# One root for two normalisations, gathers awaited by pairs, turns by halves and a store in two parts, at the layer borders of a four-layer decoder

### Which function is being tuned?

```python
def _layernorm(x, axis=-1, eps=1e-05):
    m = jnp.mean(x, axis=axis, keepdims=True)
    v = jnp.var(x, axis=axis, keepdims=True)
    return (x - m) / jnp.sqrt(v + eps)
...
def _L1_attn_ref(x, gamma, beta, Wq, Wkv, Wo):      # step a1
    mu = jnp.mean(x, axis=-1, keepdims=True)
    var = jnp.var(x, axis=-1, keepdims=True)
    xn = (x - mu) / jnp.sqrt(var + 1e-05) * gamma + beta
...
def _L2_ffn_ref(x, gate_w, w1, w2):                 # step f2: 16 experts, top 1
    dispatch = jnp.einsum('sec,sd->ecd', sec_mask.astype(tokens.dtype), tokens)
    h = jax.nn.gelu(jnp.einsum('ecd,edf->ecf', dispatch, w1))
    expert_out = jnp.einsum('ecf,efd->ecd', h, w2)
    out = jnp.einsum('sec,ecd->sd', combine_weights.astype(tokens.dtype), expert_out)
...
def _L3_attn_ref(x, W_in, b_in, W_g, b_g, W_out, b_out):   # step a3: gated scan
    gate = jax.nn.sigmoid(jnp.einsum('bsc,cd->bsd', combined, W_g) + b_g)
    new = g * state + (1.0 - g) * si                # one step of the scan
    out = jnp.einsum('bsc,cd->bsd', jnp.concatenate([embed, states], axis=-1), W_out) + b_out
...
def _L3_ffn_ref(x, wg, we):                         # step f3: 128 experts, top 2
    yb = jnp.einsum('ecd,edf->ecf', buf.reshape(E, C, d), we).reshape(E * C, d)
    y = (g1 * v1)[:, None] * yb[idx1] + (g2 * v2)[:, None] * yb[idx2]
...
x = x + _L1_attn_ref(_layernorm(x, axis=-1), L1_attn_gamma, L1_attn_beta, ...)
...
x = x + _L3_ffn_ref(_layernorm(x, axis=-1), L3_ffn_wg, L3_ffn_we)
```

### Which lines change?

- The two roots of a1 become one: 1/sqrt(v(1 + eps) + eps^2).
- TensorE turns four tiles when four are normalised, and the other four when all are, in a0, a1, a2, a3 and x3.
- After f2 the gathers are awaited in four pairs of tiles, and the statistics of a3 are taken tile by tile right behind each tile's update. The statistics of a3 as a block of their own go.
- After f3 the second gather is awaited in pairs, and the output leaves in two transfers of four tiles.
- The products for lambda and one copy of a row of biases (`gain_rows`), which stood between f1 and the normalisation of a2, go ahead of f1.
- In the scan the output's last products come before the value weights of x3, not after them.
- Some semaphores are shared (`x0_lines`, `a2_bias` go).

```diff
             for t in range(NT):
                 if t == 0:
-                    pe.wait_ge(s["h_ready"], NT * LN[name] + NT - 1)
-                elif t == NT - 1:
+                    pe.wait_ge(s["h_ready"], NT * LN[name] + (4 if name in BY_HALVES else NT - 1))
+                elif t == (4 if name in BY_HALVES else NT - 1):
                     pe.wait_ge(s["h_ready"], NT * LN[name] + NT)
                 mm = pe.transpose(PS[:, t // 4, (t % 4) * P:(t % 4 + 1) * P], H[:, t, :], ident)
...
-                pe.wait_ge(s["attn3_loaded"], 16)
-                value_weights("x3")
                 pe.wait_ge(s["g_states"], 1)
                 for c in range(2):
                     pe.matmul(PS[:, c, :], states[:, P * c:P * c + P], wouts_wide, start=False, stop=True).then_inc(s["g_out"], 1)
+                pe.wait_ge(s["attn3_loaded"], 16)
+                value_weights("x3")
...
-                pool.tensor_tensor(var, v, eps_col[:, 0:n], ALU.add)
+                if name == "a1":
+                    pool.tensor_scalar(var, v, 1.0 + EPS, EPS * EPS, ALU.mult, ALU.add)
+                else:
+                    pool.tensor_tensor(var, v, eps_col[:, 0:n], ALU.add)
                 pool.drain()
-                last = pool.tensor_tensor(r, var, half, ALU.pow)
-                if name == "a1":
-                    for a, b, op in ((r, r, ALU.mult), (var, v, ALU.mult), (var, eps_col[:, 0:n], ALU.add), (var, half, ALU.pow)):
-                        pool.drain()
-                        pool.tensor_tensor(var, a, b, op)
-                    pool.drain()
-                    last = pool.tensor_tensor(r, r, var, ALU.mult)
-                last.then_inc(s["ln_rstd_ready"], n)
+                pool.tensor_tensor(r, var, half, ALU.pow).then_inc(s["ln_rstd_ready"], n)
...
             # VectorE, routed2
                 for t in range(NT):
-                    if t % 4 == 0:
-                        dve.wait_ge(s[("gathered0", "gathered1")[t // 4]], 16 * NT // 2)
+                    if t % 2 == 0:
+                        dve.wait_ge(gathered[t // 2], 32)
                     dve.scalar_tensor_tensor(X[:, t], got[:, 0, t], stat[:, 7, t:t + 1], X[:, t], ALU.mult, ALU.add)
+                    tile_statistics("a3", t, t)
+                for t in range(NT):
+                    tile_norm("a3", t, t)
...
             # VectorE, routed3
-                for i in range(2):
-                    dve.wait_ge(s[("gathered0", "gathered1")[i]], 16 * NT // 2 + 16 * NT)
-                    for t in range(NT):
-                        dve.scalar_tensor_tensor(X[:, t], got[:, i, t], stat[:, 3 + i, t:t + 1], X[:, t], ALU.mult, ALU.add)
-                    dve.drain()
+                dve.wait_ge(s["c_loaded"], 16 + 16 * NT)
+                for t in range(NT):
+                    dve.scalar_tensor_tensor(X[:, t], got[:, 0, t], stat[:, 3, t:t + 1], X[:, t], ALU.mult, ALU.add)
+                dve.drain()
+                for t in range(NT):
+                    if t % 2 == 0:
+                        dve.wait_ge(gathered[t // 2], 64)
+                    last = dve.scalar_tensor_tensor(X[:, t], got[:, 1, t], stat[:, 4, t:t + 1], X[:, t], ALU.mult, ALU.add)
+                    if t % 4 == 3:
+                        last.then_inc(s["x_final"], 1)
...
-            experts("f1")
             pairs = W["a2_lambda"].rearrange("p (i j d) -> p i j d", i=2, j=2)
...
-            dve.tensor_copy(gain_rows, W["a2_lnb"].unsqueeze(1).broadcast_to([P, 8, 16])).then_inc(s["a2_bias"], 1)
+            dve.tensor_copy(gain_rows, W["a2_lnb"].unsqueeze(1).broadcast_to([P, 8, 16])).then_inc(s["lam_in"], 1)
+            experts("f1")
             layernorm("a2", lambda h: half_added(1, h))
...
-            layernorm("a3")
             gated_scan()
...
-            sp.wait_ge(s["x_final"], 1)
-            sp.dma_start(out.rearrange("(t p) d -> p t d", p=P), X[:]).then_inc(s["stored"], 16)
-            sp.wait_ge(s["stored"], 16)
+            for h in range(2):
+                sp.wait_ge(s["x_final"], h + 1)
+                sp.dma_start(out.rearrange("(t p) d -> p t d", p=P)[:, 4 * h:4 * h + 4], X[:, 4 * h:4 * h + 4]).then_inc(s["stored"], 16)
+            sp.wait_ge(s["stored"], 32)
```

More of the change, by code:

```diff
@@ L70 @@
 LN = {n: k for k, n in enumerate(ORDER)}
+BY_HALVES = ("a0", "a1", "a2", "a3", "x3")
 FOLLOWING = dict(zip(ORDER, ORDER[1:]))
@@ L264, in decoder_program @@
         names = """x_loaded loaded rest_loaded attn1_loaded attn3_loaded zeroed zero_stored ln_stats_ready ln_rstd_ready h_ready ht_product ht_ready p_rope p_added
-            p_staged p_hs p_scores p_taken p_probs vsrc_ready scores_ready probs_ready shifted w_q_staged w_k_staged w_av a2_made a2_copied a2_bias a2_biased sum_ready normalised squared diff_sum spread_staged spread_turned turned
+            p_staged p_hs p_scores p_taken p_probs vsrc_ready scores_ready probs_ready shifted w_q_staged w_k_staged w_av a2_made a2_copied a2_biased sum_ready normalised squared diff_sum spread_staged spread_turned turned
             turned_copied qk_ready v_ready v_staged v_cleared av_ready o_ready ot_staged wo_own_ready y_ready y_added q_wide q_wide_staged off_ready
-            x0_residual x0_lines x0_split lines_ready d_source d_kv d_kv_staged d_distance d_abs d_hat d_keys d_values d_spread_copied d_products d_scores
+            x0_residual x0_split lines_ready d_source d_kv d_kv_staged d_distance d_abs d_hat d_keys d_values d_spread_copied d_products d_scores
             d_shifted d_exps d_weights d_spread d_weighed d_summed b_unit_ready b_qk_read b_staged b_v_ready b_v_staged b_wv b_wv_staged b_context b_context_staged b_scores
@@ L271, in decoder_program @@
             g_sig g_states g_out e_mask e_rank e_slots e_scattered e_turned e_copied e_out e_ocopied e_wloaded x_final stored routing_logits routing_shift
-            routing_exp gathered0 gathered1"""
+            routing_exp"""
         s = {n: sem(n) for n in names.split()}
@@ L275, in decoder_program @@
         ring_loaded = [sem(f"ring_loaded{i}") for i in range(RING2)]
+        gathered = [sem(f"gathered{i}") for i in range(NT // 2)]
         z_loaded = [sem(f"z_loaded{i}") for i in range(2)]
@@ L350, in _ @@
                 sp.dma_start(w2buf[:, b], dram["w2"][RING2 + b]).then_inc(ring_loaded[b], 16)
-            for h in range(2):
-                sp.wait_ge(s[("gathered0", "gathered1")[h]], 16 * NT // 2)
+            for pair in range(NT // 2):
+                sp.wait_ge(gathered[pair], 32)
             sp.dma_start(pack["attn3"], dram["attn3"]).then_inc(s["attn3_loaded"], 16)
@@ L414, in sampling_rows @@
                 pe.matmul(PS[0:NQ, 5, 2 * P:2 * P + 1], point_row, ident[:, 0:1], start=True, stop=True)
-                pe.matmul(PS[:, 5, 0:P], W["ones"], kv_bias[:, 0], start=True, stop=True).then_inc(s["x0_lines"], 1)
+                pe.matmul(PS[:, 5, 0:P], W["ones"], kv_bias[:, 0], start=True, stop=True).then_inc(s["off_ready"], 1)
             def sampling_queries(i):
@@ L523, in centre_values @@
                 pe.matmul(PS[:, 7, P:2 * P], o_feat[:], centring, start=True, stop=True).then_inc(s["a2_made"], 1)
-                pe.wait_ge(s["a2_bias"], 1)
+                pe.wait_ge(s["lam_in"], 2)
                 pe.matmul(PS[:, 6, 2 * P:3 * P], o_tok[:], ident[:, 0:1].broadcast_to([P, P]), start=True, stop=True).then_inc(s["a2_made"], 1)
@@ L1599, in gather @@
                     pool.indirect_dma_start(dst[:, t], None, src, bass.IndirectOffsetOnAxis(ap=slot_i[:, index, t:t + 1], axis=0),
-                                            bounds_check=n_rows - 1, oob_is_err=False).then_inc(s[done[2 * t // NT]], 16)
+                                            bounds_check=n_rows - 1, oob_is_err=False).then_inc(done[t // 2], 16)
             def routed2():
@@ L1611, in routed2 @@
                     pool.wait_ge(s[("c_stored0", "c_stored1")[h]], 16)
-                gather(got[:, 0], outs2, 0, SLOTS2, ("gathered0", "gathered1"))
+                gather(got[:, 0], outs2, 0, SLOTS2, gathered)
             def routed3():
@@ L1619, in routed3 @@
                     pool.wait_ge(e_stored[b], 16 * NC // BUF3)
-                for i in range(2):
-                    gather(got[:, i], outs3, 2 * i, SLOTS3, ("gathered%d" % i,) * 2)
+                gather(got[:, 0], outs3, 0, SLOTS3, [s["c_loaded"]] * (NT // 2))
+                gather(got[:, 1], outs3, 2, SLOTS3, gathered)
             pool.memset(minus_half[:], -0.5)
@@ L2019, in sampling_rows @@
             def sampling_rows():
-                dve.wait_ge(s["x0_lines"], 1)
+                dve.wait_ge(s["off_ready"], 1)
                 dve.tensor_copy(point_base[0:NQ], PS[0:NQ, 5, 2 * P:2 * P + 1])
@@ L2039, in offset_positions @@
                 y, _, _ = places(a, b)
-                dve.wait_ge(s["off_ready"], i + 1)
+                dve.wait_ge(s["off_ready"], i + 2)
                 dve.scalar_tensor_tensor(by_query(y), by_query(PS[0:NQ, OFFSET_BANK[i]]), point_base[0:NQ],
@@ L2407, in _ @@
```

(2 more changed lines are left out.)

### What did one profiled run look like?

One profiled execution on the slowest core, in us unless ns is written; L12 is line 12 of the kernel. 1 busy time (PEld: TensorE's weight loads), 2 busy tenths in 40 slices (PEclk: granted clock), 3 DMA queues, 4 the chain that ended last, 5 costly groups with the idle time before them and its releaser, 6 DMA issues.

```text
span 980.7 us, 20103 instructions
## 1 busy us (share of the span) xinstructions
PE 688.8 (70%) x7947; PEld 492.4 (50%) x7947; DVE 547.6 (56%) x1238; ACT 325.7 (33%) x617; POOL 288.8 (29%) x358
## 2 busy tenths in 40 slices
PE   2774699988959999677896666566294489983050
PEld 2552244455647886455564454445284267762040
DVE  6678777745547665487445675676301424455421
ACT  1111556632210224354333553553031146551010
POOL 3222011104446554201245354001302102230615
PEclk9978899999979999889998775788577679997575
DMA  9200000001100000000050000000142500005162
GB/s 340 118 1 3 6 7 7 3 1 34 39 9 1 2 2 2 1 2 1 17 196 1 1 1 1 1 1 1 48 144 71 220 1 2 2 3 214 41 178 59
DMA packets 30637, 43.70 MB, mean 45 GB/s; under 512 B 8816, under 2 KB 22256, under 8 KB 30048
## 3 DMA queue, kind: packets, MB, share of 16 engines
q1 hardware_dynamic: 23584, 36.10, 10.8%
q0 software_dynamic: 1808, 4.07, 1.4%
q10 hardware_dynamic: 5168, 2.46, 0.9%
HBM read 34.58 MB, written 7.60 MB: 43 GB/s over the span
## 4 chain that ended last, share of the span: by engine, by line
issue 42%; PE 26%; POOL 12%; DVE 8%; POOLq 6%; DMA 3%; ACT 2%; DVEq 1%; ACTq 0%
PE PS L812 9%; POOLq L1590 3%; POOL X L1589 3%; PE PS L820 3%; POOL ln_rstd L1466 2%; POOLq L1465 2%; PE PS L873 2%; PE PS L839 2%; PE PS L970 2%; POOL hatm L1599 2%; PE PS L978 2%; PE PS L865 1%; POOL slots L1594 1%; POOL mx L1507 1%; POOL probs L1512 1%
## 5 line engine op out<-in xcount | busy, mean ns | idle before, releaser
L1464 POOL TENSOR_TENSOR ln_var<-ln_mv,eps_col 128x1 f32<-128x1 f32 (+1 forms) x66 | 16.5, 250 | 246.1 <-DVE ln_mv L1669 223.4
L812 PE MATMUL PS<-HT,arena 128*128 128x256 f32 x320 | 80.7, 402 | 1.9 <-ACT HT L1125 1.0
L919 PE MATMUL PS<-HT,wx 128*128 128x512 f32 x160 | 76.1, 600 | 1.6 <-ACT HT L1123 1.6
L1589 POOL TENSOR_TENSOR X<-X,arena 128x512 f32<-128x512 f32 x40 | 50.6, 1267 | 76.8 <-DVE arena L1662 76.6
L812 PEld LDWEIGHTS PS<-HT,arena 128*128 128x128 f32 x320 | 62.3, 201 | 15.5 <-issue 2.9
L381 PE MATMUL PS<-pack_const,H 128*128 128x128 f32 x88 | 17.9, 359 | 61.5 <-DVE H L1674 48.4
L1662 DVE TENSOR_TENSOR arena<-arena,PS 128x512 f32<-128x512 f32 x40 | 27.5, 687 | 58.7 <-ACT arena L1361 58.7
L1662 DVE TENSOR_TENSOR hatm<-PS,pack_const 128x512 f32<-128x512 f32 x64 | 41.0, 684 | 29.6 <-PE PS L812 29.6
L927 PEld LDWEIGHTS PS<-wx,arena 128*128 128x128 f32 x320 | 42.2, 195 | 25.7 <-issue 15.3
L1568 POOL TENSOR_TENSOR probs<-probs,rden 128x512 f32<-128x512 f32 x32 | 32.7, 1042 | 75.4 <-DVE rden L2113 74.9
L1361 ACT ACTIVATE arena<-PS 128x512 f32<-128x512 f32 x40 | 23.9, 598 | 76.8 <-PE PS L919 76.8
(11 more groups left out here) (404 smaller groups left out, 1699.6 us busy)
## 6 DMA issues: line engine op xcount, KB each, us to landing
arena<-in_w SPq DMA_DIRECT2D x16, 512.0 KB, 5.2
arena<-in_w SPq DMA_DIRECT2D x8, 1024.0 KB, 11.3
wx<-in_moe SPq DMA_DIRECT2D x20, 192.0 KB, 2.4
arena<-in_attn SPq DMA_DIRECT2D x1, 3072.0 KB, 16.3
slots<-hat SPq DMA_DIRECT2D x1, 2048.0 KB, 8.7
arena<-in_attn SPq DMA_DIRECT2D x1, 2048.0 KB, 7.7
probs<-slots SPq DMA_DIRECT2D x8, 256.0 KB, 4.2
outs<-hatm ACTq DMA_DIRECT2D x8, 256.0 KB, 3.5
```

The source lines that it names most:

```text
L812: mm = pe.matmul(PS[:, (2 * (n % 2) + i) if rope else n % 4, 256 * c:256 * c + 256], weight[:, f * P:(f + 1) * P], tokens, start=True, sto ...
L919: mm = pe.matmul(bank(2 * h + i), wx[:, p, i], HT[:, 512 * h:512 * h + 512], start=True, stop=True)
L1589: pool.tensor_tensor(x, x, moe_t[:, h], ALU.add).then_inc(s["m_added"], 1)
```

### How long did it take before?

| what | us |
|---|---|
| time, median of 3 runs (lowest to highest) | 986.51 (986.45 to 988.53) |
| the profiled execution's own time | 983.17 |
| its span | 980.7 |
| TensorE matmuls busy | 688.8 (70%) |
| VectorE busy | 547.6 (56%) |
| ScalarE busy | 325.7 (33%) |
| GpSimd busy | 288.8 (29%) |
| mean granted TensorE clock, share of full speed | 0.852 |
| the output's store is issued at | 977.11 |

### What did the forecast say?

Layer borders, chains on which every engine waits, were taken to bound the span. Cuts of 5.0 + 1.3 + 3.6 + 3.8 + 1.0 + 2.2 = 16.9 us, kept as 15.5, gave 971 us, range 967 to 977.

### Did it help?

New time over old: 0.9877, so faster.

The kernel after takes 974.70 us (median, 971.41 to 978.66) beside 987.39 us for the kernel before, now over four runs. The ratio on record is 0.9877, 95% interval 0.9855 to 0.9899, so 1.2% faster; the two medians divided give 0.9871. The profiled execution took 971.41 us, the shortest of the four; its span is 969.6 us beside 980.7 us: 11.1 us less.

What follows compares the result with a forecast made beforehand.

Steps and rivals of the forecast that it cites:

- One root for two: Border into a1: with one root a half, the second half's normalisation begins at 275.9 instead of 280.90, 5.0 us off.
- Lambda products and a copy off the chain of a2: Border into a2: both move to where VectorE waits; the last addition then sets the start, 1.3 us off.
- Turns by halves: At a1, a2, a3 and x3: first four turns run under the second normalisation, about 0.9 us each, 3.6 us together.
- Nothing at a0: Border into a0: the turns wait for loads instead, so turning by halves gains nothing.
- Statistics during the gathers: Ahead of a3: six tiles done earlier, first root during gathers; second normalisation at 766.0 instead of 769.82, 3.8 us off.
- Value weights out of the scan's way: In the scan: value weights no longer stand before its output, 1.04 us, counted as 1.0 us.
- Updates in pairs and two stores: At the end: two updates remain after the last gather instead of eight, and half the store, 2.2 us off.
- Given back: Loss to smaller steps with more drains and turns slow after a pause; cut lowered from 16.9 to 15.5 us.
- The way to slower: Two short bursts of turns leave TensorE at its lower clock, some 5 us in each of four attention stages: 990 us; slower 0.02.

### Why was the prediction nearly right, and where its terms were off?

The forecast was 971 us (967 to 977), from a cut of 16.9 us at the layer borders less 1.4 us given back. The kernel fell from 987.39 to 974.70 us, inside the range and 3.7 us above the forecast. The main cause of the gain is the one forecast: the chains between the layers, on which all engines wait, became shorter. In the traces they lost 14.9 us, the largest part at the twofold normalisation: with the second root put back alone the kernel took 980.39 us, 0.9943 of the kernel before, with it gone 974.70 and, in a second set of runs, 976.19 us, 0.9877 and 0.9880. So the one root makes about half of the gain. One step of the forecast yielded nothing that the time shows, the statistics taken during the gathers, and the range was wide enough to hold that.

Term by term:

- **One root for two, 5.0 us forecast.** From the last addition of f0 to the second normalisation of a1 the chain lost 4.71 us, 8.03 to 3.32 us. Right as to the chain. Put into the kernel before by itself it made 984.02 us out of 985.53, a ratio of 0.9965, which by its interval leaves 1.4 to 5.4 us of the cut in the time.
- **Lambda products and a copy off the chain of a2, 1.3 us.** 1.29 us, 4.31 to 3.02. Right as to the chain. But in all six traces with this move the attention of a2 took 78.45 to 78.95 us and f2 up to its first gather 68.41 to 68.77, in the two without it 77.65 and 77.66, and 67.65 and 67.71: 0.8 to 1.3 us came back in a2 and 0.7 to 1.1 in f2, more than the cut. No run moves these products alone, so the cause of the loss stays open.
- **Turns by halves, 0.9 us at each of four borders.** It was 0.6 us (3.52 to 2.92). Eight turns in a row take 1.97 us, and the forecast left about half of that for the last four; in a burst of their own they took 1.11 to 1.12 us. They also begin later: 1.17 us behind the start of the second normalisation ahead of a3, as they wait for its last tile, where the eight turns began at seven tiles, 0.91 us behind it. The term was too large by a third.
- **Nothing at a0.** The turned input of a0 was ready at 16.43 us for 16.62. Right.
- **Statistics during the gathers, 3.8 us ahead of a3.** The chain did lose 3.34 us, 6.89 to 3.55, and yet the step to the time failed: with the statistics put back as a block the kernel took 975.24 and 976.20 us, against 974.70 and 976.19. The times alone leave some 3 us either way, but the traces show the whole of it taken back behind the border. In three traces with the statistics by pairs and the turns by halves the scan took 8.4 to 8.5 us, the attention of x3 100.3 to 100.4 and f3 64.8 to 65.1 up to its first gather; in two with the block 6.8, 99.5 and 62.2 to 62.8. In a second trace of each, TensorE was granted 0.50 for 7.13 us from the first turn into a3, with the block for 3.61 us.
- **Value weights out of the scan's way, 1.0 us.** In the kernel after the scan's stretch lost 0.47 us, because its first wide products ran at the lower clock, a pair in 2.08 us for 1.77; with the statistics as a block it lost 2.1 us, the turns by halves included.
- **Updates in pairs and two stores, 2.2 us.** 2.71 us: from the last gathers' landing to the end 6.04 and 3.33 us.
- **Given back, 1.4 us.** Here the forecast was short. It was 3.8 us on balance in the pair of traces, and 5.6 us in the four stages whose lengths repeat in a second trace (a2 0.83, f2 0.85, x3 0.88, f3 3.00). The largest part goes by TensorE's clock: the 16 routing products of f3 took 3.53 us at a granted clock of 0.59, for 2.02 us at 1.00, and a later part of its experts kept TensorE busy 12.12 us at 0.91, for 10.69 us at 0.94.

The way to slower that the forecast named, turns in two bursts that leave TensorE at its lower clock in the attention stages, was half right: the clock did take back part of the gain, but some 5 us at each of four stages was far too much, and the bursts are not the cause everywhere. With the turns begun at seven tiles again the attention of a2 stayed at 78.48 us; that of x3 became 2.1 us shorter, 98.22 for 100.36 us, and the kernel took 977.22 us, which its interval does not set apart from 974.70.

The Trainium skill, page "TensorE: Matmul & The Clock Gate", Part 1, says that "the default state is throttled, and activity releases the throttle". The traces agree for the start of a stage: in the kernel after, behind 23 us of idle time, the first eight turns and 32 products of f3's experts ran at 0.50, and those from 930.35 to 940.00 us at 1.00. By that rule alone the scan behind the shorter idle time would not be the slower one, and here it was: 19.4 us of idle time were followed by a scan of 8.41 us, 22.9 us by one of 6.83.

### What carries over to other kernels?

Where one short chain between stages holds every engine, count what each link costs and remove links: two roots into one formula gave more than any overlap here. Judge an overlap by the stages behind it too, in the granted clock and the length of the same matmuls, and undo it alone: a chain that is 3.3 us shorter in the trace showed no gain in the time. When the same program spreads by 1%, compare stretches between fixed points over several traces, and see which differences follow the code.

### What did the runs show of the hardware?

- The kernel after ran between 970.18 and 981.14 us, at mean granted clocks of 0.838 to 0.852. Part of it lies in two stages: the expert loop of f0 took 60.51 us at a granted clock of 1.00 in one trace of the kernel after and 62.21 us at 0.97 in the other, and the attention of a1 127.85 and 129.99 us at 0.98 and 0.96.
- Other stretches repeat to 0.3 us over traces whose code is the same from a2 on, though the program began them up to 10 us earlier or later (f3 up to its first gather: 65.06, 64.92 and 64.80 us).
- The copy of a 128x128 row of biases took 1.18 us on VectorE while GpSimd added 512 columns, and 0.22 us where GpSimd was idle.
